# Key and query rotation of the second cross-attention layer placed on GpSimd, and small-head transposes placed one round after their scores

**Profile.** How to read it: one execution, slowest core, us unless ns; L and a number is a source line. 1 busy time by engine, 2 the same in 40 slices (tenths; PEclk the granted TensorE clock), 3 DMA queues, 4 the chain that set the end, 5 groups by cost and what they waited for, 6 DMA issues and landing times.

```text
span 1733.4 us, 25667 instructions
## 1 busy us (share of the span) xinstructions
PE 1504.1 (87%) x9775; PEld 940.2 (54%) x9792; DVE 1032.4 (60%) x1947; ACT 733.3 (42%) x1740; POOL 220.4 (13%) x198
## 2 busy tenths in 40 slices
PE   5869999998998878888889979879996689999788
PEld 2535555554565445555556874554663445545546
DVE  5783223225666677767776676834776876585631
ACT  2362111113665555444554346246864554262220
POOL 1140000000000100000001000000073124324200
PEclk9978999999899889899999899878998899999989
DMA  7020211003000300000000100010001100000000
GB/s 226 13 85 1 87 28 28 1 1 146 2 2 2 110 7 7 7 7 7 7 1 1 67 20 1 0 74 1 2 2 63 50 0 2 2 1 2 26 0 25
DMA packets 21645, 48.11 MB, mean 28 GB/s; under 512 B 1426, under 2 KB 16787, under 8 KB 20372
## 3 DMA queue, kind: packets, MB, share of 16 engines
q1 hardware_dynamic: 21524, 46.47, 7.7%
HBM read 41.22 MB, written 5.24 MB: 27 GB/s over the span
## 4 chain that ended last, share of the span: by engine, by line
PE 68%; DVE 22%; issue 4%; ACT 3%; POOL 1%; DMA 0%; SPq 0%; DVEq 0%; ACTq 0%; POOLq 0%
PE PS L643 51%; PE PS L835 5%; DVE work L2070 4%; PE PS L705 4%; PE PS L873 2%; PE PS L655 2%; PE PS L1118 2%; PE PS L917 2%; DVE WA L1977 2%; DVE small L1657 1%; DVE work L1967 1%; DVE work L1965 1%; DVE WA L1963 1%; DVE WA L1962 1%; POOL XN L622 1%
## 5 line engine op out<-in xcount | busy, mean ns | idle before, releaser
L643 PE MATMUL PS<-XT,WB 128*128 128x512 f32 x656 | 299.0, 605 | 0.0
L643 PEld LDWEIGHTS PS<-XT,WB 128*128 128x128 f32 x656 | 125.5, 194 | 142.2 <-issue 140.6
L1372 ACT ACTIVATE work<-PS,small 128x128 f32<-128x128 f32 x512 | 140.8, 412 | 75.5 <-DVE small L1892 75.5
L1866 DVE TENSOR_TENSOR work<-PS,work 128x512 f32<-128x512 f32 x48 | 33.1, 691 | 171.3 <-PE PS L643 171.2
L643 PE MATMUL PS<-XT,WA 128*128 128x512 f32 (+1 forms) x248 | 112.0, 602 | 3.6 <-DVEq L2073 3.6
L1328 ACT ACTIVATE work<-PS 128x512 f32<-128x512 f32 x48 | 28.7, 597 | 194.6 <-PE PS L643 194.6
L1892 DVE TENSOR_REDUCE small<-PS 128x4 f32<-128x512 f32 x128 | 82.2, 684 | 43.6 <-PE PS L643 43.6
L643 PE MATMUL PS<-WA,XT 128*128 128x256 f32 (+2 forms) x416 | 87.7, 369 | 4.7 <-DVE XT L1912 3.0
L2070 DVE SCALAR_TENSOR_TENSOR work<-PS,vec,work 128x508 f32<-128x508 f32 (+2 forms) x108 | 80.2, 743 | 13.1 <-DVE work L2070 6.9
L835 PE MATMUL PS<-WB,work 128*128 128x256 f32 x384 | 86.6, 379 | 0.0
L705 PEld LDWEIGHTS PS<-cst,work 128*128 128x128 f32 x512 | 57.8, 146 | 49.2 <-issue 49.2
(11 more groups left out here) (354 smaller groups left out, 2876.3 us busy)
## 6 DMA issues: line engine op xcount, KB each, us to landing
WB<-in_l0f SPq DMA_DIRECT2D x8, 768.0 KB, 7.6
WB<-in_l1x SPq DMA_DIRECT2D x1, 6144.0 KB, 17.7
WB<-in_l0f SPq DMA_DIRECT2D x32, 96.0 KB, 6.7
WB<-in_l2f SPq DMA_DIRECT2D x1, 3072.0 KB, 10.1
WA<-in_l3a SPq DMA_DIRECT2D x1, 2624.0 KB, 8.9
WB<-in_l3f SPq DMA_DIRECT2D x1, 2064.0 KB, 7.7
WA<-in_l1f SPq DMA_DIRECT2D x1, 2056.0 KB, 10.3
C<-in_ctx SPq DMA_DIRECT2D x2, 1024.0 KB, 7.6
```

Of the source, the lines that this page charges most:

```text
L643: mm = lambda o, l, r, s, e: nc.tensor.matmul(o, l, r, start=s, stop=e)
L1372: f(wk(12288 + (u % 8) * G + h * P, P), bank(j)[:, h * P:(h + 1) * P], ACT.Exp, bias=sm(704 + (u % 8) * 4 + h, 1)).then_inc(*act_step(*([j ...
```

**Timings so far.**

| what | value |
|---|---|
| time, median of 3 runs | 1735.06 us (1734.28 to 1740.1) |
| profiled execution, its own time | 1735.14 us |
| profiled execution, span | 1733.4 us |
| TensorE busy | 1504.1 us (87%) |
| VectorE busy | 1032.4 us (60%) |
| ScalarE busy | 733.3 us (42%) |
| GpSimd busy | 220.4 us (13%) |
| mean granted TensorE clock | 0.922 |

**Task.**

```python
def rms_norm(x, w, eps=1e-6):
    var = jnp.mean(jnp.square(x), axis=-1, keepdims=True)
    return x * jax.lax.rsqrt(var + eps) * w

def rotate_half(x):
    x1, x2 = jnp.split(x, 2, axis=-1)
    return jnp.concatenate([-x2, x1], axis=-1)

# q: 16 heads, k: 4 heads, head size 128; q and k are normed, then
q = q * cos + rotate_half(q) * sin
k = k * cos + rotate_half(k) * sin
# scores, softmax over own (causal) and context keys, times values, times wo
```

**Change tried.** In `l1x`, the rotation of keys and queries is done by GpSimd in four tensor_tensor operations for each tile of 128x512, except the keys and first two queries of group 0, which stay on VectorE. The multiplication of the keys by their inverse norm goes to GpSimd as well, from group 1; its reciprocal stays on VectorE, now at the end of a round. In `heads_plan`, the transposes come one round after their scores (before: two) and the value products and projections move with them.

```diff
 def heads_plan(sums_at=None):
-    for r in range(PAIRS + 5):
+    for r in range(PAIRS + 4):
         if r < PAIRS:
             l += [("s", 2 * r), ("s", 2 * r + 1)]
-        if 2 <= r < PAIRS + 2:
-            l += [("t", 2 * r - 4), ("t", 2 * r - 3)]
-        if 4 <= r < PAIRS + 4 and r % 2 == 0:
-            l += [("pv", r // 2 - 2)]
-        if r >= 12 and (r - 12) % 8 == 0:
-            l += [("o", (r - 12) // 8)]
+        if 1 <= r < PAIRS + 1:
+            l += [("t", 2 * r - 2), ("t", 2 * r - 1)]
+        if 3 <= r < PAIRS + 3 and r % 2 == 1:
+            l += [("pv", r // 2 - 1)]
+        if r >= 11 and (r - 11) % 8 == 0:
+            l += [("o", (r - 11) // 8)]
...
+        pool_rot = WB[:, 6144:6144 + G]
+        def turned_by_dve(w, what):
+            return w == 0 and what != 2 and what != 3
...
@@ GpSimd @@
+            def turn(q, cos, sin):
+                h = lambda ap, lo: ap[lo:lo + 64]
+                t = r3(pool_rot, P)
+                bc = lambda ap, lo, n: ap[lo:lo + n, :].unsqueeze(1).to_broadcast([n, 4, P])
+                nc.gpsimd.tensor_tensor(h(t, 0), h(q, 64), bc(sin, 64, 64), ALU.mult).then_inc(pool_own, 1)
+                nc.gpsimd.tensor_tensor(h(t, 64), h(q, 0), bc(sin, 0, 64), ALU.mult).then_inc(pool_own, 1)
...
+                nc.gpsimd.tensor_tensor(q, q, bc(cos, 0, P), ALU.mult).then_inc(pool_own, 1)
...
+                nc.gpsimd.tensor_tensor(q, q, t, ALU.add).then_inc(pool_own, 1)
...
+            pool.wait_ge(wb_in, 16)
+            pool.wait_ge(key_rooted.sem, key_rooted.next())
             for w in range(8):
+                kk = l1x_k(w, 1)
+                for what in ("k", 0, 1, 2, 3):
+                    if not turned_by_dve(w, what):
+                        pool.wait_ge(to_turn.sem, to_turn.next())
+                        if what == "k":
+                            turn(kk, kcos, ksin)
+                        else:
+                            turn(r3(l1x_q(w, what), P), qcos, qsin)
+                pool.wait_ge(key_rooted.sem, key_rooted.next())
+                if w == 0:
+                    pool.sem_inc(turned.sem, turned.give())
+                else:
+                    nc.gpsimd.tensor_tensor(kk, kk, r3(l1x_root, P), ALU.mult).then_inc(turned.sem, turned.give())
                 lo = w % 4 * 16
                 pool.wait_ge(head_squares.sem, head_squares.next())
...
@@ ScalarE: after the squares of keys and queries @@
-                        f(l1x_sq(0), bank(j), ACT.Square).then_inc(*act_step(act_to_dve))
+                        f(l1x_sq(0), bank(j), ACT.Square).then_inc(*act_step(act_to_dve if turned_by_dve(w, "k") else to_turn))
...
@@ VectorE @@
-            def prepare(w, r):
-                if r == 0:
-                    dve.wait_ge(act_to_dve.sem, act_to_dve.next())
-                if r == 1:
-                    dve.wait_ge(act_to_dve.sem, act_to_dve.next())
-                    kk, root = l1x_k(w, 1), l1x_root
-                    v.reciprocal(root, root).then_inc(*dve_step())
-                    dve.wait_ge(*dve_last())
-                    rotate(kk, kcos, ksin)
-                    v.tensor_tensor(kk, kk, r3(root, P), ALU.mult).then_inc(*dve_step())
-                    dve.wait_ge(*dve_last())
-                for hh in ((0, 1), (2, 3), (), ())[r]:
-                    dve.wait_ge(act_to_dve.sem, act_to_dve.next())
-                    rotate(r3(l1x_q(w, hh), P), qcos, qsin)
-                if r == 1:
-                    dve.sem_inc(turned.sem, turned.give())
+            def first_turn(r):
+                kk = l1x_k(0, 1)
+                if r == 0:
+                    dve.wait_ge(act_to_dve.sem, act_to_dve.next())
+                    rotate(kk, kcos, ksin)
+                    for hh in range(2):
+                        dve.wait_ge(act_to_dve.sem, act_to_dve.next())
+                        rotate(r3(l1x_q(0, hh), P), qcos, qsin)
+                if r == 1:
+                    root(0)
+                    dve.wait_ge(*dve_last())
+                    v.tensor_tensor(kk, kk, r3(l1x_root, P), ALU.mult).then_inc(*dve_step(key_rooted))
+
+            def root(w):
+                dve.wait_ge(key_normed.sem, key_normed.next())
+                v.reciprocal(l1x_root, l1x_root).then_inc(*dve_step(*([key_rooted] if w else [])))
 
             for t in range(-3, 36):
...
-                if w < 8 and r != 3:
-                    prepare(w, r)
+                if w == 0:
+                    first_turn(r)
                 if 0 <= t < 32:
...
+                if 1 <= w < 8 and r == 1:
+                    root(w)
```

More of the change, by code:

```diff
@@ L255, in build @@
         half_steps, turned, head_squares, head_roots = Handoff("half_steps"), Handoff("turned"), Handoff("head_squares"), Handoff("head_roots")
+        to_turn, key_normed, key_rooted = Handoff("to_turn"), Handoff("key_normed"), Handoff("key_rooted")
         key_squares, key_roots, scaled_keys, to_park = Handoff("key_squares"), Handoff("key_roots"), Handoff("scaled_keys"), Handoff("to_park")
@@ L434, in l1x_v @@
             return wk((12288 + i * 1024 if g == 0 else 6144 + i * 1024 if i < 2 else 8192 + i * 1024) + kc * G, G)
+        pool_rot = WB[:, 6144:6144 + G]
+        qcos, qsin, kcos, ksin = (sm(128 + i * P, P) for i in range(4))
+        def turned_by_dve(w, what):
+            return w == 0 and what != 2 and what != 3
         l1x_root, head_sums = WA[:, 4400:4400 + G], l1x_sq(1)
@@ L545, in _ @@
             roots()
-            for w in range(8):
+            def turn(q, cos, sin):
[4 more added lines that the diff above has]
+                nc.gpsimd.tensor_tensor(h(t, 64), h(q, 0), bc(sin, 0, 64), ALU.mult).then_inc(pool_own, 1)
+                pool_steps[0] += 2
+                pool.wait_ge(pool_own, pool_steps[0])
+                nc.gpsimd.tensor_tensor(q, q, bc(cos, 0, P), ALU.mult).then_inc(pool_own, 1)
+                pool_steps[0] += 1
+                pool.wait_ge(pool_own, pool_steps[0])
+                nc.gpsimd.tensor_tensor(q, q, t, ALU.add).then_inc(pool_own, 1)
+                pool_steps[0] += 1
+                pool.wait_ge(pool_own, pool_steps[0])
+            pool.wait_ge(wb_in, 16)
+            pool.wait_ge(key_rooted.sem, key_rooted.next())
+            for w in range(8):
+                kk = l1x_k(w, 1)
[11 more added lines that the diff above has]
+                    nc.gpsimd.tensor_tensor(kk, kk, r3(l1x_root, P), ALU.mult).then_inc(turned.sem, turned.give())
                 lo = w % 4 * 16
@@ L1421, in _ @@
                         act.wait_ge(*full(j))
-                        f(l1x_root, bank(j), ACT.Sqrt, bias=vec("eps6"), scale=1.0 / P).then_inc(*act_step(act_to_dve))
+                        f(l1x_root, bank(j), ACT.Sqrt, bias=vec("eps6"), scale=1.0 / P).then_inc(*act_step(key_normed))
                         act.wait_ge(*act_last())
@@ L1430, in _ @@
                         f(l1x_q(w, hh), bank(j), ACT.Copy).then_inc(*act_step())
-                        f(l1x_sq(1 + hh), bank(j), ACT.Square).then_inc(*act_step(act_to_dve))
+                        f(l1x_sq(1 + hh), bank(j), ACT.Square).then_inc(*act_step(act_to_dve if turned_by_dve(w, hh) else to_turn))
                         act.wait_ge(*act_last())
@@ L1948, in _ @@
             ln("l1x")
-            qcos, qsin, kcos, ksin = (sm(128 + i * P, P) for i in range(4))
             v.tensor_scalar(qcos, cst("cosx"), vec("qn"), None, ALU.mult).then_inc(*dve_step())
@@ L1952, in _ @@
             v.tensor_scalar(kcos, cst("cosx"), vec("kn"), None, ALU.mult).then_inc(*dve_step())
-            v.tensor_scalar(ksin, cst("sinx"), vec("kn"), -1.0, ALU.mult, ALU.mult).then_inc(*dve_step())
+            v.tensor_scalar(ksin, cst("sinx"), vec("kn"), -1.0, ALU.mult, ALU.mult).then_inc(*dve_step(key_rooted))
             dve.wait_ge(*dve_last())
@@ L1990, in _ @@
                 base = 704 + (t % 4) * 16
-                if w < 8 and r == 3:
-                    prepare(w, r)
                 if 0 <= t < 32:
```

**Effect.** Change in run time: -3.1%.

| what | before | changed |
|---|---|---|
| time, median | 1734.99 us (4 runs, 1734.28 to 1740.1) | 1682.24 us (4 runs, 1674.45 to 1691.83) |
| ratio, 95% interval | | 0.9691 [0.9662, 0.972] |
| profiled execution: its own time, span | 1735.14, 1733.4 us | 1674.45, 1672.7 us |
| mean granted TensorE clock | 0.922 | 0.945 |
| GpSimd busy | 220.4 us | 416.8 us |

The changed kernel is 3.1% faster, about 53 us. The next lines are the windows of the kernel before and of the changed kernel, cut where the score matmuls of the second cross layer begin, where its last probability transposes begin, and where those of the second set of small heads begin. The columns are those of the earlier trace rows.

A forecast was written before the change was run, and what follows sets the result against it. TensorE, with holes caused by VectorE, was taken to bound the second cross layer; some 42 of 60.4 us of waits would go, with nothing from clock or small heads, giving 1693 us (1682 to 1712).

The forecast's parts named there:

- the rotation left VectorE: Second cross layer: some 5 x 4 operations of 0.69 us, about 14 us a group, go from VectorE to GpSimd.
- the bounding engine: Second cross layer: TensorE bounds, with holes; a usual group took about 44 us, TensorE busy 36.7 us of it.
- Some 42 us of the waits will go: Second cross layer: of TensorE's 60.4 us of waits some 42 us go; the rest stays or returns.
- Denser work gains no clock: Second cross layer: TensorE's clock was 0.93 even in the window without holes, so denser work gains no clock.
- GpSimd needs about 28 us a group, within 37 us: Second cross layer: 21 GpSimd operations of 1.04 us, 22 us, with waits and its present 3.3 us about 28 us.
- contention only as a loss of GpSimd's: Cross-layer rival: sharing memory access makes GpSimd's operations 2.02 us, a group about 48 us, kernel about 1763 us; slower: chance 0.08.
- The small heads: no change within 2 us: Small heads: TensorE was busy 59.6 of 60 us, so the shorter distance from scores to transposes changes nothing within 2 us.

**Why the prediction was near in the cross layer and wrong about the rest.**

The forecast was 1693 us (1682 to 1712), 42 us less than before. The kernel took 1682.24 us; its ratio of 0.9691 to the kernel before makes 1681 us of the 1735 us from which the forecast set out, just below the range. The direction and the mechanism in the cross layer were right. Wrong were two terms put at nothing: what TensorE's clock gives back, and any gain outside the cross layer, where the missing 10 us lie.

**The main cause, as forecast: the rotation left VectorE.** Before, VectorE set the pace of the cross layer. Between the row maxima and the scaled probabilities lay up to 12.7 us of reciprocal, rotation and key product, and TensorE stood idle 55.2 us of the layer's 349.6 us. With only the cross layer changed (rotation and key product on GpSimd, the reciprocal at the end of a round) the kernel took 1692.9 us, 2.5% less, and the layer 305.1 us. With the rotation kept on VectorE but put behind the scaling it took 1766.9 us, with 87.3 us of waits for rotated keys and queries. So that move within VectorE's order does not do it. Whether a finer spread over VectorE's pauses would, and what the new place of the reciprocal alone is worth, was not run. The forecast called TensorE the bounding engine; with its holes filled by throwaway matmuls the kernel kept its old time, so the chain through VectorE was the bound.

**"Some 42 us of the waits will go".** The cross layer's change alone brought 42.2 us, and this agreement is partly luck. The layer lost 44.6 us, of which idle time is 35.0 us, less than forecast, and 9.6 us are TensorE's own work, done faster at a higher clock, which the forecast had put at nothing. The two misses cancel.

**"Denser work gains no clock".** This step failed. The granted clock is the share of full speed at which TensorE was let run. The forecast took a window with a granted clock of 0.93 for one without holes, but a hole of 7.7 us had ended inside it, at 722.36 us, and the half clock that followed was in its average. In the changed kernel such windows show 1.00, and the layer 0.98 after 0.91. The clock pays only together with the other part: when TensorE was kept busy through the waits by throwaway matmuls, with VectorE's work as before, the layer's clock rose to 0.98 and the kernel took 1736.2 us (ratio 0.9995, 0.9983 to 1.0007), because VectorE still paced it. The Trainium skill, "TensorE: Matmul & The Clock Gate", section "HAM oscillation — how this bites in real kernels", describes this fall to half rate after idle gaps and counts half of the throttled time as lost. The traces here agree on the fall (eight transposes 1.97 us after a hole, 1.04 us otherwise), and not on the loss where another engine sets the pace.

**"GpSimd needs about 28 us a group, within 37 us".** Its operations took 1.27 us and not 1.04 us, and most groups settled at 39.5 us; it was ready in time, so this held in substance. The forecast knew contention only as a loss of GpSimd's. Not foreseen was that VectorE slows beside it: a scaling of 128x256 went from a mean of 0.35 to 0.80 us, the small product behind the maxima from 0.16 to 0.42 us. Over the layer that is 58 us and 16 us of VectorE's time given back, of some 103 us taken away, and VectorE's busy time fell only from 250.5 to 221.1 us. The Trainium skill, "SBUF — State Buffer", section "Who interferes with whom", says that a VectorE instruction with two inputs in SBUF contends with a GpSimd instruction that reads SBUF, and that a tensor_scalar can contend too, when it runs in a mode that uses both port pairs. The small product has two inputs in SBUF, and the trace agrees. The scaling is a tensor_scalar: four of them took 5.29 us while GpSimd rotated and 1.14 us when it had nothing left. In which mode they ran, no run here shows.

**"The small heads: no change within 2 us", and nothing for the rest of the kernel.** This step holds the missing microseconds. In a profiled execution of the changed kernel near its median (1683.14 us) the cross layer is 44.9 us shorter than before, the second small heads are 4.3 us shorter, and the code between the two, which the change does not touch, is 5.3 us shorter. The remaining stretches are together 2.4 us longer. The new order alone brought 3.5 us (ratio 0.998, 0.9964 to 0.9996), so it is small and its lower end is inside the forecast's 2 us. With the new order alone, TensorE was busy at the beginning of the first small heads as much as before, and what changed there was the clock, from 0.50 to 0.70 in one window of 10 us and from 0.85 to 1.00 in the next. In the untouched code the clock was 0.91 after 0.88. A count of waits could not show either.

**What stays open.** Cross layer alone and order alone multiply to 0.9733, and two series of the whole change gave 0.9691 and 0.969: some 7 us more, uncertain by an estimated 5 to 6 us. Between single executions of the whole change and of the cross layer's change alone, 4.4 us of this lie in the second small heads (122.4 us after 126.8) and 2.9 us in the untouched code before them (232.9 us after 235.8). But that untouched code took 238.2 us in the kernel before and 232.8 us in the kernel with the rotation put behind the scaling, and the small heads, in their old order, 126.7 and 123.8 us. So both change by 3 to 5 us with something other than their code, through spells of half clock. Whether the new order removes such spells or only happens to fall well was not separated.

**What to carry to other kernels.**

Look at a hole's engine in the timeline, from the operand's arrival to the signal. If its stream is unbroken there, something has to leave that stretch. Putting it later in the same engine's order may only move the hole, as it did here; moving it to an idle engine paid, although each operation was slower there. Price two things besides the operations. One is what the receiving engine does to operations of the giver that run beside it. The other is the slow clock after each hole, which here came back as time only once the holes' own cause was gone. Before calling a window free of holes, look at what happened just before it and inside it. And before crediting a gain to a changed stage, look whether stages with untouched code became shorter as well.

**What the runs showed of the hardware beyond that.**

- Beside GpSimd's float32 tensor_tensor with inputs in SBUF, VectorE's tensor_scalar with a per-partition scalar reached 1.43 us at most where it took 0.34 to 0.38 us before. Its reduction from PSUM (0.68 to 0.69 us), its copy from PSUM (0.68 us) and its reciprocal of 128x512 (3.34 us) kept their times.
- GpSimd took the same 1.27 us for 64 partitions as for 128.
- In the stretch behind the cross layer, kernels with the same code there took 364.9 us (clock 0.90) and 356.6 us (clock 0.92). Here, differences of a few tenths of a per cent between two versions of the kernel can be the clock's alone.
